# Local attention: keys turned into another PSUM bank, weights turned behind the next block's queries, exponentials in two halves of a block

### What is the reference?

```python
def _layer(x, wqkv, qs, ksc, wo, lg, lb, w1, b1, w2, b2):
    b, n, _ = x.shape
    h = shift_token(x)
    qkv = h @ wqkv                                  # 128 -> 3 x 512, 8 heads of 64
    q, k, v = jnp.split(qkv, 3, axis=-1)
    q, k, v = (to_heads(q), to_heads(k), to_heads(v))
    q = l2norm(q) * qs
    k = l2norm(k) * ksc
    q, k = rotary_xpos(q, k)
    o = local_attention(q, k, v)                    # softmax over a causal band of 64
    o = o.transpose(0, 2, 1, 3).reshape(b, n, INNER)
    x = x + o @ wo
    ...                                             # gated MLP
for l in range(DEPTH):                              # DEPTH = 2
    x = _layer(x, wqkv[l], ...)
```

### Which lines change?

On TensorE the first half of the turned weights moves from the head of a step to behind the turning of the next block's queries, and the second half from ahead of the key projection to behind the turning of the keys. The keys are turned into bank 7 instead of bank 6, so the first mixing, which writes bank 7, now waits until the keys were emptied from it. The transpose of the input moves from behind the scores to ahead of the value projection, and the value projection stands ahead of the first mixing instead of behind it. On ScalarE the second half of the exponentials of a block moves to the next step, behind the squares of the queries; the evictions of the turned weights and of the input follow the new order of TensorE. VectorE, GpSimd and the work itself are as before.

```diff
@@ -1046,10 +1046,6 @@
 
             def step(k, p, on):
                 a, b, c, e, q = k - 1, k - 2, k - 3, k - 4, 1 - p
-                if on[3]:
-                    pe.wait_ge(*s.exped(2 * c + 1))
-                    pe.wait_ge(*s.k_ready(c + 1))
-                    turn_probs(0)
                 if on[1]:
                     pe.wait_ge(*s.ht_ready(k))
                     pe.wait_ge(*s.q_rot(a))
@@ -1062,27 +1058,37 @@
                                             m.c("ident"))
                     last.then_inc(s.q_turned.sem, 1)
                 if on[3]:
-                    pe.wait_ge(*s.exped(2 * c + 2))
-                    turn_probs(1)
+                    pe.wait_ge(*s.exped(2 * c + 1))
+                    pe.wait_ge(*s.pt_ready(2 * c - 1))
+                    turn_probs(0)
                 if on[1]:
                     pe.wait_ge(*s.k_rot(a))
                     project_to(1, 1, q, s.k_done)
                 if on[2]:
                     pe.wait_ge(*s.k_norm(b + 1))
-                    pe.wait_ge(*s.pt_ready(2 * b - 1))
+                    pe.wait_ge(*s.divided(2 * c - 1))
                     for i in range(4):
-                        last = pe.transpose(m.ps[6][:, i * S:(i + 1) * S], fields.QN[:, p, 1, i * S:(i + 1) * S],
+                        last = pe.transpose(m.ps[7][:, i * S:(i + 1) * S], fields.QN[:, p, 1, i * S:(i + 1) * S],
                                             m.c("ident"))
                     last.then_inc(s.k_turned.sem, 1)
+                if on[3]:
+                    pe.wait_ge(*s.exped(2 * c + 2))
+                    turn_probs(1)
+                if on[0]:
+                    pe.wait_ge(*s.xs_ready(k + 1))
+                    pe.wait_ge(*s.q_rot(k))
+                    pe.transpose(m.ps[0][:, 0:S], fields.XS[:, p, :], m.c("ident")).then_inc(s.x_turned.sem, 1)
+                if on[2]:
+                    pe.wait_ge(*s.v_ready(b))
+                    pe.wait_ge(*s.divided(2 * c))
+                    project_to(2, 2, p, s.v_done)
                 if on[3]:
                     pe.wait_ge(*s.v_ready(c + 1))
                     pe.wait_ge(*s.pt_ready(2 * c + 1))
                     pe.wait_ge(*s.divided(2 * c - 1))
+                    if on[2]:
+                        pe.wait_ge(*s.k_ready(b + 1))
                     mix(q, 0)
-                if on[2]:
-                    pe.wait_ge(*s.v_ready(b))
-                    pe.wait_ge(*s.divided(2 * c))
-                    project_to(2, 2, p, s.v_done)
                 if on[4]:
                     pe.wait_ge(*s.divided(2 * e + 2))
                     pe.wait_ge(*s.added(e))
@@ -1107,10 +1113,6 @@
                                              fields.KT[rows, i, :], start=False, stop=i == W - 1,
                                              skip_group_check=True)
                     last.then_inc(s.scored.sem, 1)
-                if on[0]:
-                    pe.wait_ge(*s.xs_ready(k + 1))
-                    pe.wait_ge(*s.q_rot(k))
-                    pe.transpose(m.ps[0][:, 0:S], fields.XS[:, p, :], m.c("ident")).then_inc(s.x_turned.sem, 1)
                 if on[3]:
                     pe.wait_ge(*s.pt_ready(2 * c + 2))
                     if on[2]:
@@ -1148,23 +1150,33 @@
 
             def step(k, p, on):
                 a, b, c, e = k - 1, k - 2, k - 3, k - 4
+                if on[1]:
+                    squares(0, a, s.q_done, s.q_ss, s.q_sq)
                 if on[3]:
-                    evacuate(c, 0)
-                if on[1]:
-                    squares(0, a, s.q_done, s.q_ss, s.q_sq)
+                    exp(c, 1 - p, 1)
                 if on[2]:
                     act.wait_ge(*s.q_turned(b + 1))
                     act.wait_ge(*s.scored(b))
                     act.activation(fields.QT[:, :, :].rearrange("p c s -> p (c s)"), m.ps[3][:, :],
                                    ACT.Copy).then_inc(s.q_ready.sem, 1)
                 if on[3]:
-                    evacuate(c, 1)
+                    evacuate(c, 0)
                 if on[1]:
                     squares(1, a, s.k_done, s.k_ss, s.k_sq)
                 if on[2]:
                     act.wait_ge(*s.k_turned(b + 1))
-                    act.activation(fields.KT[:, :, :].rearrange("p c s -> p (c s)"), m.ps[6][:, :],
+                    act.activation(fields.KT[:, :, :].rearrange("p c s -> p (c s)"), m.ps[7][:, :],
                                    ACT.Copy).then_inc(s.k_ready.sem, 1)
+                if on[3]:
+                    evacuate(c, 1)
+                if on[0]:
+                    act.wait_ge(*s.x_turned(k + 1))
+                    act.wait_ge(*s.k_done(k - 1))
+                    act.wait_ge(*s.v_done(k - 1))
+                    act.activation(fields.HT[0:64, p, :], m.ps[0][0:64, 0:S], ACT.Copy)
+                    act.activation(fields.HT[64:128, p, 1:S], m.ps[0][64:128, 0:S - 1],
+                                   ACT.Copy).then_inc(s.ht_ready.sem, 1)
+                if on[2]:
                     act.wait_ge(*s.v_done(b + 1))
                     act.wait_ge(*s.mixed(2 * b - 2))
                     act.activation(fields.V[:, p, :, 0:LD], m.ps[2][:, :].rearrange("p (h d) -> p h d", h=LH),
@@ -1175,15 +1187,6 @@
                     act.activation(fields.OT[:, :], m.ps[3][:, :], ACT.Copy).then_inc(s.ot_ready.sem, 1)
                 if on[2]:
                     exp(b, p, 0)
-                if on[0]:
-                    act.wait_ge(*s.x_turned(k + 1))
-                    act.wait_ge(*s.k_done(k - 1))
-                    act.wait_ge(*s.v_done(k - 1))
-                    act.activation(fields.HT[0:64, p, :], m.ps[0][0:64, 0:S], ACT.Copy)
-                    act.activation(fields.HT[64:128, p, 1:S], m.ps[0][64:128, 0:S - 1],
-                                   ACT.Copy).then_inc(s.ht_ready.sem, 1)
-                if on[2]:
-                    exp(b, p, 1)
             pipeline(act, B, 5, step)
 
         @block.vector
```

### What does the profiler show before the change?

The page is one execution under the profiler, slowest core; times in us unless marked ns, Lnnn a source line. Parts: engine busy times, 40 slices in busy tenths (PEclk is TensorE's granted clock), DMA queues, the critical chain, the costliest instruction groups (busy, mean ns, idle before and its releaser), DMA issues. The chain is left out here.

```text
span 3288.8 us, 72407 instructions
## 1 busy us (share of the span) xinstructions
PE 2606.6 (79%) x22340; PEld 1788.8 (54%) x22340; DVE 2206.9 (67%) x5592; ACT 1560.7 (47%) x3062; POOL 1827.6 (56%) x2159
## 2 busy tenths in 40 slices
PE   5889968988778988877997443798789779878973
PEld 3555635666546666434775332465556546555652
DVE  2774656767557666556776977586757757684877
ACT  2664546676336676214664000375247327624741
POOL 2764636666236664148885532475457537654754
PEclk9999989999989999989999667899899889989986
DMA  3222200000000000000000000120022012101200
GB/s 127 88 67 67 77 22 0 0 0 0 1 1 0 0 0 0 0 15 1 0 0 14 13 0 15 40 91 31 15 79 83 1 35 95 48 0 61 97 6 26
DMA packets 98573, 100.21 MB, mean 30 GB/s; under 512 B 10144, under 2 KB 94432, under 8 KB 97760
## 3 DMA queue, kind: packets, MB, share of 16 engines
q1 hardware_dynamic: 98400, 98.04, 9.1%
HBM read 17.06 MB, written 2.10 MB: 6 GB/s over the span
## 5 line engine op out<-in xcount | busy, mean ns | idle before, releaser
L515 DVE TENSOR_REDUCE small<-banks 128x8 f32<-128x1024 f32 x384 | 465.9, 1219 | 193.3 <-PE banks L395 190.4
L366 POOL CAST blocks<-stack 32x512 fp32r<-32x512 f32 x768 | 474.0, 617 | 90.0 <-PE banks L411 33.9
L474 ACT ACTIVATE ring<-banks 128x1024 f32<-128x1024 f32 x384 | 393.4, 1024 | 183.0 <-PE banks L411 175.6
L827 POOL TENSOR_TENSOR small<-small,C 128x4 f32<-128x4 f32 (+1 forms) x144 | 175.2, 1219 | 397.3 <-DVE small L809 397.3
L411 PE MATMUL banks<-blocks,stack 128*128 128x512 f32 x768 | 307.5, 478 | 22.5 <-ACT ring L474 11.3
L1140 ACT ACTIVATE arena<-banks,arena 128x128 f32<-128x128 f32 x512 | 191.9, 456 | 148.6 <-DVE arena L1216 147.1
L454 PE MATMUL banks<-ring 128*32 128x128 f32 x6144 | 210.6, 278 | 3.1 <-ACT ring L488 1.2
L1031 PE MATMUL banks<-W,arena 128*128 128x512 f32 x384 | 209.0, 628 | 2.6 <-ACT arena L1183 2.6
L1195 DVE TENSOR_TENSOR arena<-banks,arena 128x512 f32<-128x512 f32 x128 | 87.9, 687 | 182.2 <-ACT arena L1133 182.2
L347 POOL TENSOR_TENSOR arena<-arena,ring 128x256 f32<-128x256 f32 x192 | 140.3, 738 | 115.8 <-PE banks L411 58.8
L454 PEld LDWEIGHTS banks<-ring 128*32 128x32 f32 x6144 | 158.9, 111 | 74.0 <-issue 42.6
(11 more groups left out here) (263 smaller groups left out, 6808.1 us busy)
## 6 DMA issues: line engine op xcount, KB each, us to landing
stack<-ring SPq DMA_DIRECT2D x384, 128.0 KB, 2.1
stack<-arena SPq DMA_DIRECT2D x192, 128.0 KB, 2.1
W<-experts SPq DMA_DIRECT2D x4, 1220.0 KB, 5.4
W<-weights SPq DMA_DIRECT2D x1, 4422.0 KB, 15.7
ring<-ctx_t SPq DMA_DIRECT2D x16, 256.0 KB, 2.8
blocks<-small SPq DMA_DIRECT2D x192, 16.0 KB
out<-X SPq DMA_DIRECT2D x8, 256.0 KB, 2.3
C<-consts SPq DMA_DIRECT2D x1, 643.0 KB, 4.5
```

Source lines behind the costliest of these rows:

```text
L366: pool.tensor_copy(m.QB[rows, t.par, :, j, :], m.Qd[rows, t.slot, :, t.half].bitcast(F32)).then_inc(s.blocked.sem, 1)
L474: act.activation(m.PTS[:, (2 * t.at + u) % 3], m.banks[:, 4:6, :], ACT.Exp, scale=scale).then_inc(s.exped.sem, 1)
L515: dve.tensor_reduce(m.mxs[:, t.par, 2 * u:2 * u + 2, :], m.banks[:, 2 * u:2 * u + 2, :].rearrange("p j (r s) -> p j r s", r=NU), AXX, ALU. ...
L827: pool.tensor_tensor(m.rv[:, p, 0:n], m.ve[:, p, 0:n], m.c("minus_half")[:, 0:n], ALU.pow).then_inc(s.rstd.sem, 1)
```

### How fast was the old version?

| | before |
|---|---|
| median of 3 runs | 3287.7 us (3286.33 to 3290.79) |
| the profiled execution, own time | 3290.89 us |
| its span in the trace | 3288.8 us |
| TensorE busy | 2606.6 us (79%) |
| VectorE busy | 2206.9 us (67%) |
| GpSimd busy | 1827.6 us (56%) |
| ScalarE busy | 1560.7 us (47%) |

### Faster or slower?

Change in run time: -1.4%.

The changed kernel takes 3240.55 us (median of 4 runs, 3238.84 to 3244.55) against 3287.01 us of the kernel before on the same chip: ratio 0.9861, 95% interval 0.9843 to 0.9878, about 46 us less. The prediction was 3240 us.

A forecast was written before the change was run, and what follows sets the result against it. Two loops, over the residual add and over ScalarE, were to bound each block at 9.95 us: 0.75 us less in 64 blocks, 48 us, so 3240 us, between 3210 and 3278.

The forecast's parts named there:

- The wait at the head of the queue: On TensorE, turning the first half of the weights waits for the exponentials, 37.8 us in one layer; the change moves it.
- The first loop left: Scores, VectorE's residual add, query turning, TensorE's queue to the next scores: 10.1 us, or 9.8 if the maximum begins at once.
- The second loop, over ScalarE: Exponentials 1.53 us after scores, key eviction 6.38 us later less about 1.06, mixing to scores about 3.0: 9.9 us.
- It would be slower if waits inside ScalarE's chain added 1.2 us: First mixing waits for the key eviction; period would become 11.1 us, time 3312 us; slower had chance 0.10.
- The sum: Over both layers' blocks: period 9.95 us, 0.75 us less in 64 blocks, 48 us.

The follow-up runs named there:

- run 54: Not a run label: 54 counts products in the run that added a second ScalarE copy of the key bank to the changed kernel; 3274.99 us, ratio 0.996.

### Why was the prediction right?

**The main cause.** TensorE turned the first half of one block's attention weights at the head of its in-order queue, where it waited 37.8 us in one layer for ScalarE's exponentials, and every projection of later blocks stood behind that wait. The change lets TensorE do the next block's query projection and query turning meanwhile. With the weight turning moved and the exponentials left whole, the kernel took 3253.94 us, ratio 0.9894 to the kernel before; with the turning left at the head and all the rest of the change kept, it took 3337.48 us, ratio 1.015; with both the turning and the exponentials as before, 3288.24 us, ratio 0.9992. So the moved turning carries the gain. The split exponentials add about 0.3% on top of it, cost 1.5% without it (3337.48 against 3288.24 us), and the other bank and the remaining reordering are worth nothing that can be measured by themselves; whether the moved turning needs them was not tested.

**The wait at the head of the queue would go.** Right: it fell from 37.8 us to 2.5 us in the first layer, while the engines' busy times hardly changed.

**The first loop left would be the one over VectorE's residual add, 9.8 to 10.1 us: the query turning waits for that add, and the queue runs on from there to the next scores.** Its size was right; the 9.8 was not its own sum, as 0.45 us off 10.1 us leaves 9.7. In the changed kernel the add ends 2.86 and 3.04 us in turn after the scores, the query turning starts 0.06 us behind it, and 6.87 us of TensorE's queue remain (forecast: 6.16 + 0.66 us): about 9.8 and 10.0 us in turn. Of the first kind is this block, whose scores before ended at 702.00 and whose next ones end at 712.02 (L1237 the add, L1057 the query turning, L1042 the mixing):

```profile
704.58 0.28 DVE L1237 TENSOR_TENSOR X<-banks,X 128x128 f32 x1
...
704.92 0.66 PE L1057 MATMUL banks<-C,arena 128*128 128x128 f32 x4
...
708.95 1.10 PE L1042 MATMUL banks<-arena 128*128 128x65 f32 x8 [0.23 <-ACT arena L1168]
```

Here TensorE waited 0.23 us for the key eviction. In the block after it the add ended 0.18 us later behind its scores; TensorE's value projection, the last work ahead of the mixing, ended at 718.91 and the key eviction at 718.92. So this loop has about 0.2 us to spare in one block and nearly nothing in the next.

**The second loop, over ScalarE, would take 9.9 us: 1.53 us from scores to exponentials, 5.3 us to the key eviction, 3.0 us to the scores.** This is the loop that binds by the timeline: ScalarE has no gap from the squares to the key eviction, the mixing starts about 0.05 us behind it in both kinds of blocks, and where TensorE's matmuls wait there, it is for that eviction. The sum was 0.1 us short. Measured are 1.25 us (712.02 to 713.27), 5.65 us (713.27 to 718.92) and 3.12 us (718.92 to 722.04), 10.02 us in all. The first is shorter because VectorE now takes the maximum 0.16 us after the scores instead of 0.45 us after them. The second is longer by 0.33 us: the squares start 0.21 us after the exponentials ended, as they wait for the query projection, where the operation that stood behind the exponentials in the kernel before started 0.12 us before their end (713.74 against 713.86). The query projection ends at 714.86, 0.09 us after the exponentials. So by a little the loop does not run over the first exponentials: it runs from the scores over TensorE's second mixing, output projection and query projection to the squares, and from there along ScalarE. The prediction had missed that entry, and the two errors nearly cancelled, which was luck. With the turning put back at the head, the squares started 1.56 us later behind the exponentials, the rest of ScalarE's chain kept its 3.94 us, TensorE's matmuls waited for its end in almost every block (9.9 us in 30 times in one layer), and the period grew by 1.55 us, so there this chain sets the pace. A second copy of the key bank in the chain, 0.47 us, lengthened the period by 0.53 us and the time to 3274.99 us; but it also put off the residual add by 0.8 us, and TensorE waited for the add in that run (25.8 us in 27 times), so it doesn't tell the two loops apart.

**It would be slower if waits inside ScalarE's chain added 1.2 us.** They added 0.33 us. The danger was real and lay in the pairing: with the turning left at the head, ScalarE waited 1.76 us for the query projection in that place, and the kernel became 1.5% slower.

**The sum.** 0.75 us less in 64 blocks was forecast, 48 us; the mean period went from 10.77 to 10.02 us, and the time fell by 46 us. Part of that closeness is luck: 10.71 us was taken for the period before and 9.95 us for the one after, 0.06 and 0.07 us short, and the difference came out right.

### What carries over to other kernels?

In an in-order queue, look at what stands behind a wait: if work of another block is ready there, move it ahead, and the wait is hidden as far as that work reaches: in one layer 37.8 us of it became 2.5 us. Then follow the loops that are left before counting the gain, as the period can't fall below the longest one. Idle weight loads alone don't name it: here they stood still for about 1 us per block ahead of the mixing (27.8 us in 28 times) and as long ahead of the query turning (25.8 us in 27 times), and the two loops were within 0.25 us of each other. By these rows, shortening one of them alone would have gained little; no run tested it. Two moves that look independent can depend on each other: the second exponentials behind the squares gained 0.3% when the squares' input no longer waited for the first exponentials, and cost 1.5% when it did.

### What did the runs show of the hardware?

A VectorE operation on two small SBUF operands can be held up by GpSimd. With a second copy of the key bank on ScalarE, a 128x4 product took 1.00 us when it started at 705.11, just after a GpSimd multiplication that ran from 705.05 to 706.09, and it ended with it, at 706.11; 0.95 us earlier the same product took 0.17 us. In that run 54 such products began inside this multiplication, and each ended 0.02 us after it. The 128x16 maximum of the normalization fits this in the changed kernel, 0.78 us at 710.42, ending at 711.20 with a GpSimd addition that ended at 711.18; as every one of these began inside such an addition, its time alone isn't seen:

```profile
709.88 1.30 POOL L1015 TENSOR_TENSOR arena<-arena 128x512 f32<-128x512 f32 x1 [1.47 <-DVE arena L1203]
...
710.42 0.78 DVE L1245 TENSOR_TENSOR arena<-arena 128x16 f32<-128x16 f32 x1
...
711.38 2.90 POOL L1019 TENSOR_TENSOR arena<-arena,C 128x16 f32<-128x16 f32 x1 [0.20 <-DVE arena L1245]
...
713.00 0.16 DVE L1219 TENSOR_TENSOR arena<-arena 128x4 f32<-128x4 f32 x1
```

The Trainium skill, "SBUF — State Buffer", section "Who interferes with whom", states that a VectorE instruction with two SBUF inputs contends with a GpSimd instruction that reads SBUF, as its second input comes through the shared read interface. The trace agrees on the addition and the multiplication; but during the GpSimd power of 2.90 us (L1019), which reads SBUF too, the product at 713.00 took 0.16 us and was not held, as were none of the 123 products that began inside such a power in the changed kernel; so not every GpSimd instruction blocks for its whole span in this trace.
